# Second attention of a four-phase transformer kernel: four row buffers for the scatters instead of two, straight-line programs instead of loops, and identity products in two early steps

## The diff under test

The row buffers and the place registers of the second attention's router become four, chosen by the batch number modulo 4, with four scatter semaphores in place of two; ScalarE then waits for the scatter of four batches earlier. The GpSimd, ScalarE, VectorE and TensorE programs of this attention are written out for all 21 steps, while the DMA queue's program (SP) keeps its loop. TensorE gets three more products of the identity with itself at the head of steps 1 and 2, into a PSUM bank whose contents are written over later.

```diff
--- before.py
+++ after.py
@@ -106,7 +106,8 @@
 
 
 def attention_steps(engine, step):
-    steps(engine, step, B, FIRST, B - 2, B + 5)
+    for c in range(B + 5):
+        step(Item(0, c, B))
 
 
 def unrolled_steps(engine, step):
@@ -937,7 +938,7 @@
             unrolled_steps(pe, step)
 
 
-def batch_routing(nc, g, phase, experts, region, tag, scores, scored, counts, acc, expd=None):
+def batch_routing(nc, g, phase, experts, region, tag, scores, scored, counts, acc, expd=None, deep=2):
 
 
 
@@ -959,9 +960,13 @@
     r.over = sb("over", [T, 1])
     r.start = sb("start", [T, 1])
     r.place = sb("place", [T, 1])
-    r.place_i = [sb(f"place_i{p}", [T, 1], I32) for p in range(2)]
+    r.place_i = [sb(f"place_i{p}", [T, 1], I32) for p in range(deep)]
+
+    def place(n):
+        return n.parity if deep == 2 else n.quarter
+
     s = {n: g.sem(f"{tag}_{n}") for n in "made steps chosen started counted placed placing over pool_turns".split()}
-    scattered = [g.sem(f"{tag}_scattered{p}") for p in range(2)]
+    scattered = [g.sem(f"{tag}_scattered{p}") for p in range(deep)]
     r.s, r.scattered = s, scattered
     CHOICE, PLACING = 4, 3
 
@@ -1035,23 +1040,23 @@
             nc.vector.tensor_scalar(r.over[:, :], r.place[:, :], float(limit), float(experts * region), ALU.is_ge, ALU.mult).then_inc(s["over"], 1)
 
     def place_done(n):
-        nc.vector.tensor_tensor(r.place_i[n.parity][:, :], r.place[:, :], r.start[:, :], ALU.add).then_inc(s["placed"], 1)
+        nc.vector.tensor_tensor(r.place_i[place(n)][:, :], r.place[:, :], r.start[:, :], ALU.add).then_inc(s["placed"], 1)
 
     def place_in_limit(dve, n):
         dve.wait_ge(s["over"], n.count(1, 1))
-        nc.vector.scalar_tensor_tensor(out=r.place_i[n.parity][:, :], in0=r.over[:, :], scalar=r.start[:, :], in1=r.place[:, :],
+        nc.vector.scalar_tensor_tensor(out=r.place_i[place(n)][:, :], in0=r.over[:, :], scalar=r.start[:, :], in1=r.place[:, :],
                                        op0=ALU.add, op1=ALU.add).then_inc(s["placed"], 1)
 
     def scatter(pool, n, rows, to, places):
         pool.wait_ge(s["placed"], n.count(1, 1))
         pool.sem_inc(s["pool_turns"], 1)
-        pool.indirect_dma_start(out=to, out_offset=bass.IndirectOffsetOnAxis(r.place_i[n.parity][:, 0:1], 0),
-                                in_=rows[n.parity][:, :], in_offset=None, bounds_check=places - 1,
-                                oob_is_err=False).then_inc(scattered[n.parity], 16)
+        pool.indirect_dma_start(out=to, out_offset=bass.IndirectOffsetOnAxis(r.place_i[place(n)][:, 0:1], 0),
+                                in_=rows[place(n)][:, :], in_offset=None, bounds_check=places - 1,
+                                oob_is_err=False).then_inc(scattered[place(n)], 16)
 
     def scattered_all(pool):
-        for p in range(2):
-            pool.wait_ge(scattered[p], 16 * B // 2)
+        for p in range(deep):
+            pool.wait_ge(scattered[p], 16 * B // deep)
 
     r.constants, r.choose, r.count, r.place_rows, r.place_done = constants, choose, count, place_rows, place_done
     r.choose_negated, r.place_in_limit, r.chosen_step = choose_negated, place_in_limit, lambda n: (s["steps"], n.count(3, 2))
@@ -1507,10 +1512,10 @@
             prob tp prob_t mix_mm mix out_mm inverse x3 stats3 mv3 eps3 rstd3 xn3 x3_stored rows negated expd t3 xt3 logits_mm dve_turns sp_turns""".split()}
         s_ct, s_cin, s_made = psem("ct_loaded"), psem("ctx_loaded"), g.s_made
         acc = pair("acc", [T, E1], BF16)
-        rows = pair("rows", [T, ROW1])
+        rows = [sb(f"rows{k}", [T, ROW1]) for k in range(4)]
         minus_wg = sb("minus_wg", [P, 2, E1])
         expd, sums = sb("expd", [T, E1]), sb("sums", [T, 1])
-        r = batch_routing(nc, g, phase, E1, C1, "r1", lambda n: bank[7][0:T, n.rows(E1)], s["logits_mm"], bank[6][0:T, 2 * T:2 * T + E1], acc, s["expd"])
+        r = batch_routing(nc, g, phase, E1, C1, "r1", lambda n: bank[7][0:T, n.rows(E1)], s["logits_mm"], bank[6][0:T, 2 * T:2 * T + E1], acc, s["expd"], 4)
         block = nc.Block()
         with block:
             @block.sync
@@ -1550,8 +1555,8 @@
                         sp.dma_start(out[(b - 3).at()].rearrange("o t d -> t (o d)"), xs[:, (b - 3).at(), :].rearrange("t o d -> t (o d)")).then_inc(s["x3_stored"], 16)
 
                 steps(sp, step, B, FIRST, B - 2, B + 3)
-                for p in range(2):
-                    sp.wait_ge(r.scattered[p], 16 * B // 2)
+                for p in range(4):
+                    sp.wait_ge(r.scattered[p], 16 * B // 4)
                 for e in range(2):
                     sp.dma_start(g.x_first[e][:, :], g.sorted1[e * C1:(e + 1) * C1, :]).then_inc(g.s_rows[e], 16)
                 sp.wait_ge(s["x3_stored"], 16 * B)
@@ -1636,10 +1641,10 @@
                     if (b - 3).real():
                         n = b - 3
                         act.wait_ge(s["xn3"], n.count(1, 1))
-                        if (n - 2).real():
-                            act.wait_ge(r.scattered[n.parity], (n - 2).turn(16, 16))
-                        nc.scalar.copy(rows[n.parity][:, 0:D], xn3[n.parity][:, :])
-                        nc.scalar.copy(rows[n.parity][:, D:2 * D], xs[:, n.at(), :].rearrange("t o d -> t (o d)")).then_inc(s["rows"], 1)
+                        if (n - 4).real():
+                            act.wait_ge(r.scattered[n.quarter], (n - 4).turn(16, 16, 4))
+                        nc.scalar.copy(rows[n.quarter][:, 0:D], xn3[n.parity][:, :])
+                        nc.scalar.copy(rows[n.quarter][:, D:2 * D], xs[:, n.at(), :].rearrange("t o d -> t (o d)")).then_inc(s["rows"], 1)
 
                 attention_steps(act, step)
 
@@ -1709,8 +1714,8 @@
 
                         dve.wait_ge(s["expd"], n.count(1, 1))
                         dve.wait_ge(s["rows"], n.count(1, 1))
-                        nc.vector.reciprocal(rows[n.parity][:, 2 * D:2 * D + 1], sums[:, :])
-                        nc.vector.tensor_copy(rows[n.parity][:, 2 * D + 1:ROW1], r.number[:, n.at()])
+                        nc.vector.reciprocal(rows[n.quarter][:, 2 * D:2 * D + 1], sums[:, :])
+                        nc.vector.tensor_copy(rows[n.quarter][:, 2 * D + 1:ROW1], r.number[:, n.at()])
                         r.place_in_limit(dve, n)
                     if (b - 2).real():
                         norm(b - 2, 3, mv3, rstd3, xn3, s["t3"], s["rows"])
@@ -1720,6 +1725,8 @@
             @block.tensor
             def _(pe):
                 def step(b):
+                    if not b.looped() and b.c in (1, 2):
+                        g.keep_busy(bank[7], 3)
                     if b.real():
                         pe.wait_ge(s["xn2"], b.count(1, 1))
                         if (b - 1).real():
```

## The program it belongs to

```python
x = x + attention1(ctx, ctx, layernorm(x), Wk, Wv, bv, Wq, bq, Wo, bo)   # one head of width 256
x = x + ffn1(layernorm(x), Wg, w1, w2)

# ffn1: 16 experts of width 1024, each takes at most C = 112 rows
gate = softmax(xr @ Wg); idx = argmax(gate, axis=1)
onehot = one_hot(idx, E)
loc = sum((cumsum(onehot, axis=0) - 1) * onehot, axis=1)     # place within the expert
dispatched = zeros((E, C + 1, d)).at[idx, min(loc, C)].set(xr)
h = relu(einsum('ecm,emf->ecf', dispatched, w1)); y = einsum('ecf,efm->ecm', h, w2)
out = y[idx, loc] * gate[idx] where loc < C
```

## The kernel as it stood

| what | value |
|---|---|
| median of 3 runs | 807.62 us (806.69 to 811.54) |
| the profiled execution | 808.64 us, span in the profile 806.6 us, mean granted clock 0.96 |
| TensorE (PE) busy | 729.6 us, 90% |
| VectorE (DVE) busy | 419.6 us, 52% |
| ScalarE (ACT) busy | 326.0 us, 40% |
| GpSimd (POOL) busy | 218.5 us, 27% |
| PE busy and granted clock, 555 to 560 us | 3.24 of 5 us, 0.85 |
| the same, 560 to 565 us | 5.00 of 5 us, 0.81 |
| the same, 600 to 605 us | 3.25 of 5 us, 0.79 |
| the same, 605 to 610 us | 5.00 of 5 us, 0.53 |
| the same, 610 to 615 us | 4.80 of 5 us, 1.00 |
| the same, 620 to 625 us | 5.00 of 5 us, 1.00; DVE 4.16, ACT 2.87, POOL 3.09, DMA share 0.67 |

### One profiled run, no edit

One profiled execution on the slowest core, in us unless ns is written; L12 is line 12 of the kernel. 1 busy time (PEld: TensorE's weight loads), 2 busy tenths in 40 slices (PEclk: granted clock), 3 DMA queues, 4 the chain that ended last, 5 costly groups with the idle time before them and its releaser, 6 DMA issues. The chain is left out here.

```text
span 806.6 us, 19650 instructions
## 1 busy us (share of the span) xinstructions
PE 729.6 (90%) x6706; PEld 573.0 (71%) x6707; DVE 419.6 (52%) x1268; ACT 326.0 (40%) x884; POOL 218.5 (27%) x362
## 2 busy tenths in 40 slices
PE   4588999999999999999996799887989978999996
PEld 3345667676666677666665698886768768999995
DVE  2457777778877777877743222213767761111111
ACT  1316655556665555655550333322454440111110
POOL 2402233223333322333101033233444531111111
PEclk9869999999999999999997999997998996999999
DMA  4999977799888789986652469924555531899950
GB/s 151 124 142 135 161 122 113 113 146 161 113 141 140 139 145 149 164 102 98 157 158 86 137 194 243 244 64 139 174 183 161 183 94 50 270 334 339 333 186 15
DMA packets 98088, 127.12 MB, mean 158 GB/s; under 512 B 23370, under 2 KB 82995, under 8 KB 97880
## 3 DMA queue, kind: packets, MB, share of 16 engines
q1 hardware_dynamic: 89926, 114.53, 66.3%
q0 software_dynamic: 3824, 8.46, 3.9%
q10 hardware_dynamic: 4258, 3.09, 1.5%
HBM read 74.68 MB, written 22.96 MB: 121 GB/s over the span
## 5 line engine op out<-in xcount | busy, mean ns | idle before, releaser
L502 ACT ACTIVATE probs<-psum 128x448 f32<-128x448 f32 (+2 forms) x256 | 125.2, 541 | 59.9 <-PE psum L783 58.9
L661 DVE TENSOR_REDUCE neg_max<-psum 112x2 f32<-112x750 f32 x128 | 119.0, 929 | 8.2 <-PE psum L766 6.3
L766 PE MATMUL psum<-stacks 96*128 96x487 bf16 (+1 forms) x256 | 77.4, 385 | 8.8 <-DMA stacks<-q_parts 7.4
L783 PE MATMUL psum<-stacks 102*128 102x112 bf16 (+1 forms) x1024 | 77.6, 214 | 3.7 <-DMA stacks<-mt 2.0
L783 PEld LDWEIGHTS psum<-stacks 102*128 102x128 bf16 (+1 forms) x1024 | 54.3, 98 | 33.5 <-ACT probs L502 21.5
L798 PEld LDWEIGHTS psum<-probs,rings 128*32 128x32 f32 (+2 forms) x2048 | 45.0, 109 | 45.7 <-issue 35.6
L798 PE MATMUL psum<-probs,rings 128*32 128x112 f32 (+2 forms) x2048 | 76.1, 265 | 0.2 <-issue 0.2
L1951 PEld LDWEIGHTS psum<-e_xt,rings 128*128 128x128 f32 x512 | 61.5, 197 | 2.3 <-ACT e_xt L1897 1.4
L1951 PE MATMUL psum<-e_xt,rings 128*128 128x112 f32 x512 | 61.8, 280 | 0.9 <-ACT e_xt L1897 0.9
L1965 PE MATMUL psum<-rings,e_hid 128*112 128x256 f32 x256 | 57.9, 379 | 1.3 <-DVE e_hid L1924 1.3
L1917 DVE SCALAR_TENSOR_TENSOR e_y<-psum,e_x_in 112x256 f32<-112x256 f32 x16 | 7.7, 484 | 97.9 <-PE psum L1965 97.9
(11 more groups left out here) (230 smaller groups left out, 1387.0 us busy)
## 6 DMA issues: line engine op xcount, KB each, us to landing
rings<-in_L_ffn_w SPq DMA_DIRECT2D x32, 1024.0 KB, 7.0
stacks<-rings SPq DMA_DIRECT2D x96, 243.5 KB
ct_dram<-rings SPq DMA_DIRECT2D x16, 375.0 KB, 10.6
a_ct<-ct_dram SPq DMA_DIRECT2D x16, 375.0 KB, 3.4
a_ctx<-in_ctx SPq DMA_DIRECT2D x16, 375.0 KB
stacks<-q_parts SPq DMA_DIRECT2D x96, 56.0 KB
rings<-in_ctx SPq DMA_DIRECT2D x16, 256.0 KB
w<-in_L_ffn_W SPq DMA_DIRECT2D x8, 512.0 KB, 11.2
```

What stands on the lines that cost most here:

```text
L502: nc.scalar.activation(probs[k % 4][0:keys, :, :], src, ACT.Exp, scale=DH ** -0.5).then_inc(s["exp_done"], 1)
L661: nc.vector.tensor_reduce(neg_max[:, 0, h:h + 2], psum[0:T, pair:pair + 2, 0:S], AX, ALU.max, negate=True)
L766: last = nc.tensor.matmul(bank[2 - 2 * (k % 2) + j][0:rows, 0:KV], q_flat[n.third][0:QK, h * T:h * T + rows], k_stack[n.third][0:QK, h, :] ...
L783: last = nc.tensor.matmul(bank[4 + k % 2][0:wide, j * T:(j + 1) * T], k_flat[n.third][:, first:first + wide], q_stack[n.third][:, h, :], s ...
```

## Forecast, written ahead of the run

The prediction took TensorE to bound an undisturbed step of attention 1, at 5.92 us. Its terms, 8 + 1.5 + 1 = 10.5 us off 807.6 us, gave 797 us, range 792 to 804 us.

## On the chip

The changed kernel takes 798.49 us in the median of 20 runs (787.57 to 806.63), the kernel before 807.13 us in 20 runs (801.92 to 820.5). The profiled execution took 796.08 us, with a span of 794.3 us.

A forecast was written before the change was run, and what follows sets the result against it.

The forecast's parts named there:

- Full steps: Attention 1, eleven steps from 572.44 to 647.42 us: four buffers end ScalarE's scatter wait; 8 us off, bound 9.9 us.
- Start: Steps 1 and 2 of attention 1: identity products may keep the clock up for the score products; 1 us off.
- Drain: Drain of attention 1: TensorE's 2.40 us wait for a normed tile held by late row copies shrinks; 1.5 us off.
- Written-out programs: Steps of attention 1: writing them out should change little, since steps inside the loop already run at TensorE's pace.
- The next phase keeps its length: Experts 1, after attention 1: they start earlier and keep their length.

## Afterwards

### Why the prediction was right, and which terms were off

**The main cause.** With two row buffers ScalarE couldn't fill a buffer until the scatter of two batches earlier had landed; its transposed copies for TensorE stood behind that wait, and TensorE, which bounds the phase, ran dry. With more buffers the wait is gone. The numbers that show it: the changed kernel with nothing but the two buffers put back took 1.0012 (0.9959 to 1.0065) of the time before, and a kernel with four buffers but in a loop (two rounds of four steps) and without identity products took 0.9869 (0.978 to 0.9959), against 0.9853 (0.9818 to 0.9887) for the whole change. In the traces ScalarE's wait for scatters went from 29.6 us to nothing, and eleven full steps, from the mixing products of step 4 to those of step 15, from 74.98 to 63.99 us.

**The forecast was 797 us, with a range of 792 to 804 us; the median is 798.49 us.** The mechanism was the one forecast. The terms, against the traces of the profiled executions:

- *Full steps, forecast 8 us of a bound of 9.9 us (eleven steps brought down to the 5.92 us of an undisturbed one, less 2 us in reserve), measured 11.0 us.* Two things were mis-sized. The 5.92 us were read from a step inside the loop. Written out, a step takes 5.82 us, so the bound was too low by 11 x 0.10 = 1.1 us; with four buffers in a loop the eleven steps took 65.23 us, 1.2 us more than written out, which puts that share on the loop. And 2 us were held back for waits that would show behind the scatter's: none did in the changed kernel. Of the four profiles with three or four buffers only one, of the changed kernel without its identity products, had TensorE's products wait for context loads (2.2 us in all; its eleven steps took 66.41 us). So the reserve has a real cause, but one that cost next to nothing in the other three (in the looped one the weight loads waited 0.9 us, in steps of 5.91 to 5.92 us).
- *Start (from the first identity product of the phase to the mixing products of step 4), forecast 1 us from the identity products of steps 1 and 2, measured 1.7 us (26.40 to 24.70 us).* The reason holds: the score products of step 2 took 1.43 us in all four profiles with the identity products, and 2.69 to 2.71 us in all three without. The size depends on something that these products don't rule, namely when the clock rises ahead of them. In two of the profiles with them it was still at half in step 1, and the start took 26.33 us in both; in the other two it had risen, and the start took 24.70 and 23.85 us. It had risen in all three without them as well, where the start took 26.40, 26.37 and 26.42 us. So like for like the products are worth about 1.7 us; what they save after a late rise no run shows. In the whole kernel this can't be found: the products alone in the kernel before gave a ratio of 0.9984 (0.9914 to 1.0054), and 1.7 us are 0.2%.
- *Drain (from the mixing products of step 15 to the end of the phase), forecast 1.5 us, measured 1.3 us (22.55 to 21.24 us): the right size for the wrong reason.* The forecast had a wait of 2.40 us for a normed tile shrink, since its buffer hung on late row copies. That wait is 2.38 us in the changed kernel, where no row copy is late, so it wasn't the row copies that ended it. The gain lies at the head of the drain, and is the scatter wait once more. The kernel before had there, first on ScalarE and then on TensorE:

```profile
648.88 0.40 ACT L1641 COPY a_rows<-a_xn 112x256 f32<-112x256 f32 x1 [3.42 <-DMA sorted<-a_rows,r_place_i]
```

```profile
647.42 1.49 PE L1747 MATMUL psum<-a_prob_t,a_ctx 125*128 125x112 f32 x12
649.89 1.15 PE L1759 MATMUL psum<-a_xt,a_w_qk 128*128 128x112 f32 x8 [0.99 <-ACT a_xt L1596]
...
654.31 1.49 PE L1747 MATMUL psum<-a_prob_t,a_ctx 125*128 125x112 f32 x12
```

  From one group of mixing products to the next it took 6.89 us (654.31 - 647.42), and the changed kernel 5.66 us (642.13 - 636.47): 1.23 of the 1.31 us. With two buffers put back the last long step (7.49 us) ended just at the mark and counts among the eleven, which is why the drain took only 21.63 us there.
- *Written-out programs, forecast as no change:* worth 1.2 us of the eleven steps against the loop of two rounds of four, too little to be told in the whole kernel's time.
- *The next phase keeps its length:* it did, with 136.6 us from the end of this phase to the end of the span in both profiles.

The terms add up to 14.0 us for the phase, more than the forecast of 10.5 us, while the medians differ by 8.6 us and the ratio says 0.0147 x 807.13 = 11.9 us. One profile is one execution. In the seven profiles of the kernels compared here the phase begins between 544.35 and 551.62 us, behind code that none of them changes, and what follows it takes 133.6 to 136.6 us. The changed kernel's runs spread over 19 us. So the closeness of 797 to 798.49 us is partly luck; what is shown is the size within the interval of the ratio, 9.1 to 14.7 us off 807.13 us.

**The clock's share.** Before, one of the eleven steps was 10.71 us long, since after a 4.70 us wait of ScalarE TensorE idled and the clock fell to about half for a while (0.53 from 605 to 610 us). From the timeline of PE in the kernel before, from its mixing products to the next step's:

```profile
598.40 1.49 PE L1747 MATMUL psum<-a_prob_t,a_ctx 125*128 125x112 f32 x12
601.75 1.14 PE L1759 MATMUL psum<-a_xt,a_w_qk 128*128 128x112 f32 x8 [1.86 <-ACT a_xt L1596]
...
609.11 1.78 PE L1747 MATMUL psum<-a_prob_t,a_ctx 125*128 125x112 f32 x12
```

Of the 4.8 us that this step lost against 5.92 us, 1.86 us were idle time of TensorE and about 2.9 us came with the slow clock. But the fall isn't needed for the loss. The other ten steps of the kernel before lost 6.1 us together against 5.82 us each. And with two buffers put back the clock stayed at 1.00 in a window with only 2.94 of 5 us of PE work, and the eleven steps still took 73.82 us; the waits recurred there at every second step, with 8.09 to 7.49 us in place of 5.82.

**Why three buffers are enough.** A row buffer is taken from ScalarE's first copy into it until its scatter has landed. In the kernel before, the first one was filled at 570.15 us, its scatter was issued at 579.66 us, and ScalarE, which had stood ready for 4.23 us, could fill the same buffer again at 586.35 us:

```profile
570.15 0.45 ACT L1641 COPY a_rows<-a_xn 112x256 f32<-112x256 f32 x1
...
586.35 0.40 ACT L1641 COPY a_rows<-a_xn 112x256 f32<-112x256 f32 x1 [4.23 <-DMA sorted<-a_rows,r_place_i]
```

That is 16.2 us, or 2.8 steps of 5.82 us: two buffers are too few and three are enough. With three buffers in the changed kernel no wait for a scatter was left, the eleven steps took 64.06 us, and the kernel 0.9843 (0.9732 to 0.9954) of the time before. The margin is small: 17.5 us for three steps, against 9.5 us from fill to issue and at most 6.8 us from issue to landing in that run. With four buffers one scatter took 8.0 us.

### What to carry to other kernels

A buffer that an asynchronous store empties needs as many copies as steps pass between its first write and the store's landing, rounded up. Read that time from the trace and divide it by the undisturbed step: 16.2 / 5.82 = 2.8 here, so three. Look for the cost not at the waiting engine's busy share (ScalarE was at 40%) but at what stands behind the wait in its program for the engine that bounds the stretch. Read the ideal step from an undisturbed one, but if the code around it is going to change too, it may come out shorter (5.82 us in place of 5.92 us here).

### What the runs showed of the hardware

The scatters didn't land sooner when nobody waited for them; their landing time moved between kernels for a reason that isn't found. The view of the row buffers in the kernel before:

```profile
DMA to landing us min/median/max: 2.5/4.0/6.7
```

The same view of the changed kernel:

```profile
DMA to landing us min/median/max: 2.5/6.4/8.0
```

And of the changed kernel with two buffers put back:

```profile
DMA to landing us min/median/max: 2.5/6.3/6.9
```

The median from issue to landing rose from 4.0 to 6.4 us. It is tempting to blame the pace, since the DMA traffic between 590 and 645 us rose from 9.58 to 10.83 MB as the steps came faster. But with two buffers put back the steps were as slow as before (73.82 us for eleven) and the traffic was 9.98 MB, and the median was 6.3 us all the same; with the identity products alone in the kernel before it was 5.2 us. So the faster pace isn't shown to be the cause. The Trainium skill ("DMA: Bandwidth & Descriptors", section "Anatomy of one DMA — SWDGE (gpsimd) path") gives a fixed cost of about 2.0 us plus bytes over 436e3 per us, mostly spent on completion; an estimate from that page for 112 rows of 2,056 bytes is 2.5 us. The shortest landing here, 2.5 us, agrees; the median of 6.4 us is far above it. A buffer that must never wait has to be planned for the longest, 8.0 us here.

The clock at the same place of the same code differs from execution to execution. Where step 1 ran its identity products, it was already at full in two kernels and still at half in two others, whose TensorE programs are the same up to there. The Trainium skill ("TensorE: Matmul & The Clock Gate", section "Part 1: The HAM clock gate") says that the gate's period runs freely beside the kernel, so that the point of change varies from run to run. The traces agree that the point varies, with 0.85 us and 1.51 us for the same six matrix instructions; that the free-running period is the reason, no run here shows.

Nor does the length of one gap tell whether the clock falls. In the kernel before, TensorE was idle for 1.86 us until 601.75 us, and the granted clock was 0.50 from 604 to 606 us; with two buffers put back it was idle for 2.02 us until 593.11 us, and the clock was 1.00 from 592 to 597 us.
